# Key rows of a graph attention: formed by TensorE from a one-hot in place of a gather

**Profile.** The page is one execution under the profiler, slowest core; times in us unless marked ns, Lnnn a source line. Parts: engine busy times, 40 slices in busy tenths (PEclk is TensorE's granted clock), DMA queues, the critical chain, the costliest instruction groups (busy, mean ns, idle before and its releaser), DMA issues. The chain is left out here.

```text
span 6999.5 us, 68755 instructions
## 1 busy us (share of the span) xinstructions
PE 4150.6 (59%) x17043; PEld 3007.5 (43%) x17043; DVE 3437.0 (49%) x8398; ACT 1921.8 (27%) x5018; POOL 3721.1 (53%) x3581
## 2 busy tenths in 40 slices
PE   0061466666666595577764844555459946876527
PEld 0031244444444484235553733443248834554415
DVE  6931577777777412536663035632441126553461
ACT  0000466565655121013441210000112212443201
POOL 0677677777775265027772735776014434776200
PEclk9985677777777698788885977787669978998659
DMA  1020344444444275133345413436026633334400
GB/s 40 3 69 3 109 130 132 128 134 134 130 131 103 84 212 147 73 138 103 104 103 56 124 45 102 104 105 92 16 75 189 189 109 85 102 102 84 40 22 18
DMA packets 390973, 677.40 MB, mean 97 GB/s; under 512 B 127989, under 2 KB 257180, under 8 KB 387124
## 3 DMA queue, kind: packets, MB, share of 16 engines
q0 software_dynamic: 188992, 431.92, 26.0%
q1 hardware_dynamic: 201638, 241.74, 10.6%
HBM read 591.29 MB, written 81.90 MB: 96 GB/s over the span
## 5 line engine op out<-in xcount | busy, mean ns | idle before, releaser
L1425 POOL DMA_INDIRECT g1e_got<-g_table,g1e_rc x496 | 486.2, 980 | 444.8 <-DMA g1e_rc<-rec_dst 294.0
L1666 POOL DMA_INDIRECT g0e_got<-g_table,g0e_rc x496 | 602.6, 1215 | 211.2 <-issue 139.3
L1425 POOL DMA_INDIRECT g3e_got<-g_table,g3e_rc x496 | 499.1, 1006 | 281.2 <-issue 144.3
L1668 POOL DMA_INDIRECT g0e_keyed<-g_keys,g0e_rc x496 | 540.1, 1089 | 155.3 <-issue 138.9
L1425 POOL DMA_INDIRECT g2e_got<-g_table,g2e_rc x496 | 477.1, 962 | 261.7 <-issue 146.2
L257 POOL DMA_INDIRECT rec_dst<-bydst_rc,bydst_sloti x391 | 394.5, 1009 | 294.6 <-DVEq L449 175.6
L1492 PE MATMUL g2e_pa<-g2e_got,g2e_placew 128*125 128x256 f32 x992 | 345.7, 511 | 317.0 <-issue 164.2
L1705 ACT ACTIVATE g0e_spaced<-g0e_spread 125x512 bf16<-125x512 f32 x992 | 499.1, 625 | 21.8 <-PE g0e_spread L1741 20.0
L2611 PE MATMUL f_p<-f_w2s,f_hid 128*128 128x256 f32 (+1 forms) x2176 | 493.1, 383 | 12.6 <-ACT f_hid L2631 1.7
L2600 PE MATMUL f_p<-f_xt,f_w1s 128*128 128x256 f32 (+1 forms) x2176 | 489.4, 382 | 13.1 <-DMA f_b2s<-in_L_ffn_b 7.2
L2631 ACT ACTIVATE f_hid<-f_p,f_b1s 128x256 f32<-128x256 f32 (+1 forms) x544 | 256.9, 472 | 806.1 <-PE f_p L2600 806.1
(11 more groups left out here) (652 smaller groups left out, 8144.8 us busy)
## 6 DMA issues: line engine op xcount, KB each, us to landing
f_w1s<-in_L_ffn_W SPq DMA_DIRECT2D x32, 1024.0 KB, 5.6
f_w2s<-in_L_ffn_W SPq DMA_DIRECT2D x32, 1024.0 KB, 7.6
g_table<-g1t_out SPq DMA_DIRECT2D x25, 1000.0 KB
f_w1s<-in_L_ffn_w SPq DMA_DIRECT2D x40, 512.0 KB
f_w2s<-in_L_ffn_w SPq DMA_DIRECT2D x40, 512.0 KB
f_results<-f_y SPq DMA_DIRECT2D x72, 256.0 KB, 2.2
f_b2s<-in_L_ffn_b SPq DMA_DIRECT2D x80, 128.0 KB, 6.8
f_rows<-XN SPq DMA_DIRECT2D x3, 3125.0 KB
```

The lines of the kernel that those rows point to most:

```text
L1425: pool.indirect_dma_start(got[:, g % GOTS, j, :], None, table, bass.IndirectOffsetOnAxis(rc[:, g * GT + j, idx:idx + 1], 0))\
L1666: pool.indirect_dma_start(got[:, s, j, :], None, table, bass.IndirectOffsetOnAxis(rc[:, sl, j, R_IDX:R_IDX + 1], 0)).then_inc(got_in[s], 16)
L1668: pool.indirect_dma_start(keyed[:, s, j, :], None, keys, bass.IndirectOffsetOnAxis(rc[:, sl, j, R_KEY:R_KEY + 1], 0)).then_inc(got_in[s], 16)
```

**Starting point.**

| what | value |
| --- | --- |
| time, median of 3 | 7014.83 us |
| profiled execution, its own time | 7001.51 us |
| its span | 6999.5 us |
| TensorE busy | 4150.6 us (59%) |
| VectorE busy | 3437.0 us (49%) |
| ScalarE busy | 1921.8 us (27%) |
| GpSimd busy | 3721.1 us (53%) |
| mean granted TensorE clock | 0.8 |

**Reference program.**

```python
q = (x @ Wq + bq).reshape(n, 8, 32)
k = (x @ Wk + bk).reshape(n, 8, 32)
v = (x @ Wv + bv).reshape(n, 8, 32)
scores = einsum('ehd,ehd->eh', q[src], k[dst]) / sqrt(32)
m = segment_max(scores, dst)
e = exp(scores - m[dst])
z = segment_sum(e, dst)
out = segment_sum(v[src] * (e / z[dst])[:, :, None], dst)
```

**Patch.** The key table in DRAM and its gathers are dropped. The stage that forms the keys writes them to the resident buffer XN in SBUF, and TensorE multiplies the turned one-hot `placet` of each unit by the 125 key rows of the group's node tile, into two banks of PSUM. These banks are taken from the four spread buffers, of which three are left, and from a bank not used before. VectorE reads the keys from PSUM, in two halves.

```diff
@@ attention_edge_stage
-        keyed = sb("keyed", [128, DEPTH, GT, D])
-        spread = ctx.enter_context(nc.psum_tensor(f"{name}_spread", [P, 4, 512], F32))
+        spread = ctx.enter_context(nc.psum_tensor(f"{name}_spread", [P, 3, 512], F32))
+        kq = ctx.enter_context(nc.psum_tensor(f"{name}_kq", [128, GT, D], F32))
...
# GpSimd
                 for j in range(GT):
                     pool.indirect_dma_start(got[:, s, j, :], None, table,
                                             bass.IndirectOffsetOnAxis(rc[:, sl, j, R_IDX:R_IDX + 1], 0)).then_inc(got_in[s], 16)
-                    pool.indirect_dma_start(keyed[:, s, j, :], None, keys,
-                                            bass.IndirectOffsetOnAxis(rc[:, sl, j, R_KEY:R_KEY + 1], 0)).then_inc(got_in[s], 16)
...
# ScalarE
-                        act.activation(spaced[:, j, h:h + 4, :], spread[:, u % 4, :].rearrange("p (h e) -> p h e", e=128),
+                        act.activation(spaced[:, j, h:h + 4, :], spread[:, u % 3, :].rearrange("p (h e) -> p h e", e=128),
...
# TensorE
-                        pe.wait_ge(copied, g * (2 * GT) + (u + 1))
-                        pe.matmul(spread[:, u % 4, :], by_tile[:, j, :], expanded[:, s % 2, h:h + 4, :], start=True,
+                        pe.wait_ge(copied, g * (2 * GT) + (u + 2 if u >= 2 else u + 3))
+                        pe.matmul(spread[:, u % 3, :], by_tile[:, j, :], expanded[:, s % 2, h:h + 4, :], start=True,
                                   stop=True).then_inc(spread_out, 1)
+                g, s = n + 3, (k + 3) % DEPTH
+                if there(g):
+                    pe.reg_load(tile_reg, R.tile_dst[0:1, ds(g, 1)])
+                    tile = pe.snap(tile_reg, min_val=0, max_val=NT - 1)
+                    pe.wait_ge(evacuated, g + 2)
+                    if not isinstance(g, int) or g > 0:
+                        pe.wait_ge(scored, g)
+                    for j in range(GT):
+                        last = pe.matmul(kq[:, j, :], placet[:, s, j, :], keys[:, ds(tile * D, D)], start=True, stop=True)
+                        if j % 2:
+                            last.then_inc(keyed, 1)
                 g, s = n + 1, (k + 1) % DEPTH
                 if there(g):
                     pe.wait_ge(messaged, g + 1)
...
# VectorE
-                    dve.wait_ge(got_in[s], landed(g, s, 2 * GT))
-                    dve.tensor_tensor(prod[:, :, :], keyed[:, s, :, :], got[:, s, :, 0:D], ALU.mult)
+                    dve.wait_ge(got_in[s], landed(g, s, GT))
+                    for j in range(0, GT, 2):
+                        dve.wait_ge(keyed, g * 2 + (j // 2 + 1))
+                        dve.tensor_tensor(prod[:, j:j + 2, :], kq[:, j:j + 2, :], got[:, s, j:j + 2, 0:D], ALU.mult)
@@ first_graph_tables
         def finish_k(dve, t, ps, out):
-            dve.tensor_tensor(out, ps[:, 0:D], bsb[:, 2 * D:3 * D], ALU.add)
+            dve.tensor_tensor(node_tile(R.XN, t), ps[:, 0:D], bsb[:, 2 * D:3 * D], ALU.add)
...
-                          (bsb[:, 2 * D:3 * D], row_of(a["L0_gnn_bk"], P)), (keys[N:N + 1, :], zero[:, :])],
-                   store=lambda t: keys[ds(t * P, P), :])
-    return table, keys
+                          (bsb[:, 2 * D:3 * D], row_of(a["L0_gnn_bk"], P))])
+    return table
@@ first_graph_layer
-        attention_edge_stage(nc, R, "g0e", table, keys, a["spread_masks"], acc[:, :])
+        attention_edge_stage(nc, R, "g0e", table, R.XN, a["spread_masks"], acc[:, :])
```

More of the change, by code:

```diff
@@ L1632, in attention_edge_stage @@
                  "have_expanded", "spread_out", "copied", "maxed", "max_spread", "shifted", "exped", "messaged", "summed",
-                 "added", "masks_in", "dropped", "falls")
+                 "added", "masks_in", "dropped", "falls", "keyed")
         (ordered, placed, turned, evacuated, scored, scores_turned, have_expanded, spread_out,
          copied, maxed, max_spread, have_shifted, exped, messaged, summed, added, masks_loaded,
-         dropped, falls) = (sem(n) for n in names)
+         dropped, falls, keyed) = (sem(n) for n in names)
         block = ctx.enter_context(nc.Block())
@@ L1711, in _ @@
         def _(pe):
+            tile_reg = pe.alloc_register(f"{name}_pe_tile")
             def turn(n, k):
@@ L1836, in first_graph_tables @@
     table = nc.dram_tensor("g0_table", (N, 2 * D), F32).ap()
-    keys = nc.dram_tensor("g0_keys", (N + 1, D), F32).ap()
     with ExitStack() as ctx:
-        zero = ctx.enter_context(nc.sbuf_tensor("g0_zero", [1, D], F32))
         wsb = ctx.enter_context(nc.sbuf_tensor("g0_w", [128, KC, 3 * D], F32))
         bsb = ctx.enter_context(nc.sbuf_tensor("g0_b", [P, 3 * D], F32))
-        def zeros(dve):
-            dve.memset(zero[:, :], 0.0)
         def finish(dve, t, ps, out):
@@ L1850, in finish @@
             dve.tensor_scalar(out[:, 0:D], out[:, 0:D], float(DH) ** -0.5, None, ALU.mult)
-        rows_stage(nc, R, "g0qv", wsb[:, :, 0:2 * D], 2 * D, finish, before=zeros,
+        rows_stage(nc, R, "g0qv", wsb[:, :, 0:2 * D], 2 * D, finish,
                    loads=[(wsb[:, :, 0:D], chunks_of(a["L0_gnn_Wq"], D)), (wsb[:, :, D:2 * D], chunks_of(a["L0_gnn_Wv"], D)),
@@ L1857, in finish_k, with first_graph_layer @@
         def finish_k(dve, t, ps, out):
-            dve.tensor_tensor(out, ps[:, 0:D], bsb[:, 2 * D:3 * D], ALU.add)
+            dve.tensor_tensor(node_tile(R.XN, t), ps[:, 0:D], bsb[:, 2 * D:3 * D], ALU.add)
         rows_stage(nc, R, "g0k", wsb[:, :, 2 * D:3 * D], D, finish_k,
                    loads=[(wsb[:, :, 2 * D:3 * D], chunks_of(a["L0_gnn_Wk"], D)),
-                          (bsb[:, 2 * D:3 * D], row_of(a["L0_gnn_bk"], P)), (keys[N:N + 1, :], zero[:, :])],
-                   store=lambda t: keys[ds(t * P, P), :])
-    return table, keys
-def first_graph_layer(nc, R, a, table, keys):
+                          (bsb[:, 2 * D:3 * D], row_of(a["L0_gnn_bk"], P))])
+    return table
+def first_graph_layer(nc, R, a, table):
     DZ = DH + 1
@@ L3353, in program @@
                 normalize_stage(nc, R, "ln0", R.X, R.XN)
-                table, keys = first_graph_tables(nc, R, a)
+                table = first_graph_tables(nc, R, a)
                 softmax_mixer(nc, R, "m0", a["L0_mix_W_qkv"], a["L0_mix_W_out"], a["L0_mix_b_out"])
@@ L3357, in program @@
         with nc.cleanup_on_exit():
-            first_graph_layer(nc, R, a, table, keys)
+            first_graph_layer(nc, R, a, table)
         with nc.cleanup_on_exit():
```

**Estimate beforehand.** GpSimd's gathers and VectorE's own sequence were taken to limit the turn. 10.92 us plus 2.9 to 3.9 gives 13.8 to 14.8, against 12.02: 220 to 345 us more over 124 turns, so 7290 us, range 7180 to 7400.

**Effect.** New time over old: 1.0471, so slower.

| | before | after |
| --- | --- | --- |
| median | 7012.8 us (10 runs) | 7344.07 us (9 runs) |
| lowest to highest | 7005.72 to 7024.11 us | 7312.81 to 7372.34 us |
| ratio, 95% interval | | 1.0471 [1.0445, 1.0498] |
| span of the profiled execution | 6999.5 us | 7348.6 us |

The kernel became slower by 331 us. The spans of the two profiled executions differ by 349 us, and the attention stage alone accounts for it. In the profile's lines PE is TensorE, PEld its weight loads, DVE VectorE, ACT ScalarE and POOL GpSimd. The columns are the stretch and its length, busy time with the number of instructions for TensorE, its weight loads, VectorE, ScalarE and GpSimd, then the granted TensorE clock (as a share of full speed), the share of the DMA engines and GB/s.

The account below looks back on a forecast made before the run.

Parts of the forecast that it names:

- fewer gathers could save little: GpSimd, attention edge stage: dropping key gathers saves at most about 1.1 us a turn, some 136 us in all.
- the keys come late, because they queue behind the spread products: TensorE: keys follow spread products ending about 1825.6, so end at 1828.1 to 1829.1; VectorE was ready at 1824.62.
- the lost fourth buffer adds about 0.5 us: Spread products, paced by ScalarE's copies of 0.50 us: with three buffers the last waits for one copy more.
- the keys take 2.5 to 3.5 us: TensorE: eight key instructions of 256 columns, scaled from the sums into the node tile, cost 2.5 to 3.5 us.
- the loop closes over the maximum: VectorE's next maximum tree follows its product, TensorE's next spread products follow that maximum; each turn grows 2.9 to 3.9 us.
- a turn takes 13.8 to 14.8 us: Attention edge stage: each turn grows by 2.9 to 3.9 us over 10.92, against 12.02 before.
- the base of the sum: VectorE's own sequence with no wait for a gather, product to product: 10.92 us a turn.
- the 2.9 to 3.9 forecast: Growth of each turn over 10.92 us, from VectorE's product ending at 1828.7 to 1829.7, not 1825.85.
- the strongest way to the other side: TensorE delivers keys with no wait for VectorE; the turn falls to 10.92 us, about 6880 us; faster had chance 0.10.

**Why the prediction was right, and where its terms missed.**

The main cause of the 331 us is the place of the key products in TensorE's order. They stand behind the eight products that spread the scores, so VectorE, which needs them for its next product, waits for them 377.4 us in 124 turns, or 3.04 us in each. With the same products moved ahead of the spread of the maximum (the products that carry each node's maximum back to its edges), where TensorE sat idle for about 3.65 us a turn, that wait fell to 2.8 us and the kernel took 6934.25 us, 0.9913 of the kernel before, where the change as made took 1.0471 of it.

- **That fewer gathers could save little: right, but the bound was too generous.** The prediction said that without key gathers a turn could fall from 12.02 to 10.92 us at best. With the keys on time it fell to 11.59 us, from 11.99. Not all of these 0.40 us come from the gathers. VectorE's wait for gathers fell from 53.0 to 6.7 us in all, 0.37 us a turn, but its wait for the spread maximum fell as well, from 67.9 to 15.6 us, 0.42 us a turn, at a higher granted clock (0.87, where the kernel before had 0.76); longer products and idle time ahead of them took a part of both back. GpSimd's busy time over the stage fell from 1141.70 to 530.80 us after the change, while VectorE had waited only 53.0 us for what was dropped.
- **That the keys come late, because they queue behind the spread products: right.** In a turn of the changed kernel the spread products ended at 1815.39 us and the keys began at 1815.46. The Trainium skill says in "TensorE: Matmul & The Clock Gate", Part 3, The mechanism, that matrix products start and end strictly in program order. This case's trace agrees: the keys, whose inputs had been ready since 1806.33, began 0.07 us after the spread products.
- **That the lost fourth buffer adds about 0.5 us: right in size, for a loop that waits there.** With half of the key products, giving the fourth buffer back shortened the spread products from 4.15 to 3.66 us in the turns looked at, and took 50 us off, 50/124 = 0.40 us a turn. In the kernel before, taking it away changed nothing: 6997.48 against 6997.37 us.
- **That the keys take 2.5 to 3.5 us: right.** They were busy for 353.0 us, 2.85 us a turn.
- **That the loop closes over the maximum, so that the delay returns in every turn: right.** The maximum tree moved with the product, and TensorE's wait for the maximum stayed at 450.8 us in all (431.1 before).
- **That a turn takes 13.8 to 14.8 us: missed just above, at 14.88.** The failed step is the base of the sum, 10.92 us taken as the turn of VectorE's own sequence with no wait for a gather. That turn was a quick one. The turn before it had no wait for a gather at its end either and took 1813.70 - 1801.87 = 11.83 us. The lines below show the difference: the products that spread the maximum took 1.87 us there and 1.05 us in the quick turn, at a granted clock of 0.50 (1.2 GHz) from 1808.6 to 1810.6 us and of 1.00 (2.4 GHz) from 1820.4 to 1821.6, and VectorE waited 1.01 us for them, then 0.19. Over all turns of the kernel before it waited 67.9/124 = 0.55 us. The quick turn also had no idle time ahead of the one-hot, which is 47.5/124 = 0.38 us in the mean turn.

```profile
1801.87 1.23 DVE L1779 TENSOR_TENSOR g0e_prod<-g0e_keyed,g0e_got 128x1024 f32<-128x1024 f32 x1 [2.60 <-DMA g0e_keyed<-g_keys,g0e_rc]
...
1808.70 1.87 PE L1731 MATMUL g0e_pt<-g0e_new,g0e_placet 125*128 125x8 f32 x8 [3.65 <-DVEq L1801]
...
1810.60 0.19 DVE L1814 TENSOR_TENSOR g0e_shifted<-g0e_score,g0e_pt 128x32 f32<-128x32 f32 x1 [1.01 <-PE g0e_pt L1731]
...
1820.52 1.05 PE L1731 MATMUL g0e_pt<-g0e_new,g0e_placet 125*128 125x8 f32 x8 [3.00 <-DVEq L1801]
...
1821.61 0.19 DVE L1814 TENSOR_TENSOR g0e_shifted<-g0e_score,g0e_pt 128x32 f32<-128x32 f32 x1 [0.19 <-PE g0e_pt L1731]
```

Taken from the mean, the base is 11.99 us less the 0.43 us of waits for key gathers, an estimate of 11.56 us. Over that base the turn grew by about 3.3 us, inside the 2.9 to 3.9 forecast. So the growth was sized well, and the gain from the dropped gathers was taken as 1.1 us a turn where it is nearer 0.4. That accounts for 7344.07 us lying above the 7290 forecast, though inside 7180 to 7400.

Two terms within the growth were not in the sum. VectorE's product in two halves out of PSUM took 0.15 us a turn more than the one product out of SBUF. TensorE also loads the tile's number into a register ahead of the keys, and its weight loads sat idle on issue for 0.57 us there, most of it while the last spread product still ran; no run took that load away, so its share is not settled.

On the product out of PSUM, the Trainium skill states in "Perfetto Trace Analysis", Optimizing Scalar/DVE Operations, that an operation of VectorE has an access overhead of about 60 ns on SBUF and about 125 ns on PSUM. The page gives these as engine-busy times and says that the latency in a profile is about twice as long. An estimate from that page, for two operations on PSUM in place of one on SBUF, is 2 x 125 - 60 = 190 ns a turn, or 380 ns if doubled. The trace agrees in direction, and its size is nearer to the first: 2 x 691 - 1227 = 155 ns.

The prediction named as the strongest way to the other side that the keys come with no wait at all. It did not happen in this change. It did happen, but for 2.8 us, when the key products alone were moved, and then the kernel took 6934.25 us, not the 6880 us that the quick turn of 10.92 us had suggested.

**What to carry to other kernels.**

Before work is moved from a queue of its own to an engine that runs its program in order, look at what the consumer waits for last and put the new work where that engine idles, as early as its inputs allow: here the change cost 4.7% with the four key products behind the products that spread the scores, and gained 0.9% with the same four ahead of the spread of the maximum. Judge the work taken away by the waits it caused (53.0 us), not by its busy time (540.1 us of key gathers). Take the base of a sum from the mean over all turns, not from one quick turn: here the clock was at its upper level in that turn and at its lower one in the turn before.

**What the runs showed of the hardware that was not expected.**

- With the key products moved into TensorE's idle time ahead of the spread of the maximum, the mean granted clock of the stage was 0.87, where the same products behind the spread of the scores had 0.74. Both are mixes of the levels of 1.2 and 2.4 GHz. The key products took 416 ns each in place of 517, as the line of the kernel with the move shows, and VectorE's wait for the spread maximum was 15.6 us in place of 84.4.

```profile
L1733 PE MATMUL g0e_kq<-XN,g0e_placet 125*128 x992 | 267.2, 416 | 66.7 <-ACTq L1681 61.5
```

- The sums into the node tile, which directly follow the key products in the changed kernel, ran faster than before: 397 ns each in place of 467, with the same operands. With the key products moved away from them they took 472 ns (the second line below), although the mean clock of that stage was the highest of the three.

```profile
L1758 PE MATMUL g0e_pa<-g0e_msg,g0e_place 128*125 128x272 f32 x992 | 252.2, 397 | 2.2 <-DVEq L1842 2.2
```

```profile
L1758 PE MATMUL g0e_pa<-g0e_msg,g0e_place 128*125 128x272 f32 x992 | 315.3, 472 | 2.2 <-DVEq L1842 2.2
```

- The gathers that were left grew shorter too: 1073 ns each after the change and 970 with the keys moved, where each took 1215 ns when key gathers stood between them. Why is not settled. The lines are those of before and of the kernel with the move.

```profile
L1666 POOL DMA_INDIRECT g0e_got<-g_table,g0e_rc x496 | 602.6, 1215 | 211.2 <-issue 139.3
```

```profile
L1666 POOL DMA_INDIRECT g0e_got<-g_table,g0e_rc x496 | 481.1, 970 | 968.1 <-DVEq L1824 825.8
```
